# Linear attention in four pieces of 256 tokens, with the next layer's norm and logits between the gathers

### What does this kernel compute?

```python
# third layer: x is layer-normalised first, the result is added to x
phi_q = jax.nn.elu(q) + 1.0
phi_k = jax.nn.elu(k) + 1.0
kv_sum = jnp.cumsum(phi_k * v, axis=1)          # along the tokens of a sequence
context = (phi_q * kv_sum).reshape(B, L, D) * SCALE
return jnp.einsum('bld,ed->ble', context, Wo) + bo
...
# fourth layer, on the normalised x: the choice of experts
logits = x @ gate_w.T
probs = jax.nn.softmax(logits.astype(jnp.float32), axis=-1)
top_w, top_idx = jax.lax.top_k(probs, TOP_K)
top_w = top_w / jnp.sum(top_w, axis=-1, keepdims=True)
```

### What was edited?

The linear attention and the last layer become one program block. The work runs in four pieces of 256 tokens; an odd piece's running sum starts from the last column of the piece before. Gathers alternate between the two tiles of a piece. After a piece's output, its norm, turning and logits for the last layer follow in the same piece, between the adds of the next piece's gathered rows. The choice of experts is made once for the first three pieces and once for the last. ScalarE computes both parts of the features; the output bias becomes a product of a row of ones with the bias. Some tiles are shared.

```diff
+LIN_AT = (0, 512, 256)
+LG = 1280
+NQ = 4
+GQ = (N // P // NQ) * 6
+W = N // NQ
+QT = NT // NQ
...
-            return (g % NT, g // NT) if g < NG else ((g - NG) // (K0 - 2), 2 + (g - NG) % (K0 - 2))
+            q, r = divmod(g - NG, 2 * (K0 - 2))
+            return (g % NT, g // NT) if g < NG else (2 * q + r % 2, 2 + r // 2)
...
-                    for g in range(NG):
-                        add_gathered(g)
-                    for t in range(HT):
-                        gathered(t)
-                    dve.wait_ge(s_acc0, NG + HT * (K0 - 2))
-                    dve.wait_ge(s_lw, 16 * 8)
-                    dve_norm(dve, link, 2, xn, range(HT))
-                    gathered(HT)
-                    gathered(HT + 1)
-                    window(0, 0)
-                    gathered(HT + 2)
-                    window(0, 1)
-                    gathered(HT + 3)
-                    dve.wait_ge(s_acc0, NT * K0)
-                    dve_norm(dve, link, 3, xn, range(HT, NT))
-                    window(1, 0)
-                    window(1, 1)
-                    add_outputs(0)
-                    add_outputs(1)
-                    dve.wait_ge(s_xl, NT)
...
+                    def turn(j, src, q):
+                        pe.wait_ge(s_xn, 2 * NT + QT * (j + 1))
+                        pe.wait_ge(s_xnT, 12 + j - 1)
+                        for k in range(KT):
+                            for t in range(QT):
+                                c = (QT * k + t) * P
+                                ins = nc.tensor.transpose(misc[:, j % 2, c:c + P],
+                                                          src[:, QT * q + t, k * P:(k + 1) * P], identf)
+                        ins.then_inc(s_tr, 1)
+
+                    def project_lin(q, mt):
+                        w = 2 * q + mt
+                        if mt == 0:
+                            pe.wait_ge(s_xnT, 12 + at_lin(q) + 1)
+                        if w >= 2:
+                            pe.wait_ge(s_cx, w - 1)
+                        for c in (0, 2, 1):
+                            for k in range(KT):
+                                ins = nc.tensor.matmul(scores[:, mt, LIN_AT[c]:LIN_AT[c] + W],
+                                                       w1[:, c, k, mt * P:(mt + 1) * P],
+                                                       xnT[:, k, q * W:(q + 1) * W],
+                                                       start=(k == 0), stop=(k == KT - 1))
+                        ins.then_inc(s_pr, 1)
+
+                    def out_lin(q):
+                        pe.wait_ge(s_cx, 2 * q + 2)
+                        for t in range(QT * q, QT * (q + 1)):
+                            if t >= 2:
+                                pe.wait_ge(s_xl, t - 1)
+                            to = scores[:, t % 2, 1024:1024 + D]
+                            nc.tensor.matmul(to, ones_row[:], bo[0:1, :], start=True, stop=False)
+                            for k in range(KT):
+                                ins = nc.tensor.matmul(to, ctxT[:, k, t * P:(t + 1) * P], w1[:, 3, k, :],
+                                                       start=False, stop=(k == KT - 1))
+                            ins.then_inc(s_oo, 1)
+
+                    def logits(q):
+                        pe.wait_ge(s_xnT, 12 + at_ffn(q) + 1)
+                        for t in range(QT * q, QT * (q + 1)):
+                            for k in range(KT):
+                                ins = nc.tensor.matmul(scores[:, 1, LG + t * E1:LG + (t + 1) * E1], xnT[:, k, t * P:(t + 1) * P],
+                                                       gate1[:, k, :], start=(k == 0), stop=(k == KT - 1))
+                        ins.then_inc(s_lg, 1)
+
...
+                    for q in range(NQ):
+                        turn(at_lin(q), xl, q)
+                        for mt in range(KT):
+                            project_lin(q, mt)
+                        out_lin(q)
+                        turn(at_ffn(q), xn, q)
+                        logits(q)
...
+                    def features(q, mt):
+                        w = 2 * q + mt
+                        act.wait_ge(s_pr, w + 1)
+                        for x, c in ((0, 0), (1, 2)):
+                            ins = nc.scalar.activation(low[:, mt, x, :], scores[:, mt, LIN_AT[c]:LIN_AT[c] + W], ACT.Relu,
+                                                       bias=nbias[:, c, mt:mt + 1], scale=-1.0)
+                        ins.then_inc(s_re, 1)
+                        act.wait_ge(s_re, 2 * w + 1)
+                        nc.scalar.activation(low[:, mt], low[:, mt], ACT.Exp, scale=-1.0).then_inc(s_ph, 1)
+                        for x, c in ((0, 0), (1, 2)):
+                            ins = nc.scalar.activation(relu[:, mt, x, :], scores[:, mt, LIN_AT[c]:LIN_AT[c] + W], ACT.Relu,
+                                                       bias=bias[:, c, mt:mt + 1])
+                        ins.then_inc(s_re, 1)
+
+                    act.wait_ge(s_nb, 1)
+                    for q in range(NQ):
+                        norm_and_turn(at_lin(q), q)
+                        if q == NQ - 1:
+                            exp_probs(0)
+                        for mt in range(KT):
+                            features(q, mt)
+                        norm_and_turn(at_ffn(q), q)
+                    exp_probs(1)
...
+                    def window(q, mt):
+                        w = 2 * q + mt
+                        dve.wait_ge(s_ph, w + 1)
+                        dve.wait_ge(s_re, 2 * w + 2)
+                        link(nc.vector.tensor_tensor(relu[:, mt], relu[:, mt], low[:, mt], ALU.add))
+                        link(nc.vector.scalar_tensor_tensor(out=kv[:, mt, :], in0=scores[:, mt, LIN_AT[1]:LIN_AT[1] + W],
+                                                            scalar=bias[:, 1, mt:mt + 1], in1=relu[:, mt, 0, :],
+                                                            op0=ALU.add, op1=ALU.mult))
+                        before = cum[:, 0, mt, W - 1:W] if q % 2 else 0.0
+                        link(nc.vector.tensor_tensor_scan(cum[:, q % 2, mt, :], onesf.to_broadcast([P, W]), kv[:, mt, :],
+                                                          before, ALU.mult, ALU.add))
+                        nc.vector.scalar_tensor_tensor(out=ctxT[:, mt, q * W:(q + 1) * W], in0=cum[:, q % 2, mt, :],
+                                                       scalar=SCALE, in1=relu[:, mt, 1, :], op0=ALU.mult,
+                                                       op1=ALU.mult).then_inc(s_cx, 1)
+
+                    def add_outputs(q):
+                        for t in range(QT * q, QT * (q + 1)):
+                            dve.wait_ge(s_oo, t + 1)
+                            nc.vector.tensor_tensor(X[:, t, :], scores[:, t % 2, 1024:1024 + D], X[:, t, :],
+                                                    ALU.add).then_inc(s_xl, 1)
+                        dve.wait_ge(s_xl, QT * (q + 1))
+
+                    def norm_lin(q):
+                        dve.wait_ge(s_acc0, NG + GQ * (q + 1))
+                        dve_norm(dve, link, 2 + at_lin(q), xl, range(QT * q, QT * (q + 1)))
+
+                    def norm_ffn(q):
+                        dve_norm(dve, link, 2 + at_ffn(q), xn, range(QT * q, QT * (q + 1)))
...
+                    for g in range(NG):
+                        add_gathered(g)
+                    gathered(0, 0, GQ)
+                    norm_lin(0)
+                    for q in range(1, NQ):
+                        gathered(q, 0, 4)
+                        window(q - 1, 0)
+                        gathered(q, 4, 7)
+                        window(q - 1, 1)
+                        gathered(q, 7, 10)
+                        add_outputs(q - 1)
+                        norm_ffn(q - 1)
+                        gathered(q, 10, GQ)
+                        norm_lin(q)
+                    select(0)
+                    window(NQ - 1, 0)
+                    window(NQ - 1, 1)
+                    add_outputs(NQ - 1)
+                    norm_ffn(NQ - 1)
+                    select(1)
...
+                    for g in range(NG, NT * K0):
+                        t, k = gather_at(g)
+                        pool.wait_ge(s_acc0, g - NG + 1)
...
```

More of the change, by code:

```diff
@@ L1497, in sbf, with at_lin, at_ffn @@
                 return ffn.enter_context(nc.sbuf_tensor(name, shape, dt))
+            xl = sbf("xn_lin", [P, NT, D])
+            low = sbf("low", [P, 2, 2, W])
+            relu = sbf("relu", [P, 2, 2, W])
+            kv = sbf("kv", [P, 2, W])
+            cum = sbf("cum", [P, 2, 2, W])
+            ctxT = sbf("ctxT", [P, KT, N])
+            ones_row = sbf("ones_row", [1, P])
+            nbias = sbf("minus_bias", [P, 3, KT])
+            s_re, s_nb = sem("lin_relu"), sem("minus_bias_ready")
+            s_pr, s_ph, s_cx, s_oo, s_xl = (
+                sem("lin_projected"), sem("lin_phi"), sem("lin_context"),
+                sem("lin_out"), sem("lin_added"))
```

(137 more changed lines are left out.)

### Where does the old version spend its time?

One profiled execution on the slowest core, in us unless ns is written; L12 is line 12 of the kernel. 1 busy time (PEld: TensorE's weight loads), 2 busy tenths in 40 slices (PEclk: granted clock), 3 DMA queues, 4 the chain that ended last, 5 costly groups with the idle time before them and its releaser, 6 DMA issues. The chain is left out here.

```text
span 1100.1 us, 16801 instructions
## 1 busy us (share of the span) xinstructions
PE 723.0 (66%) x6078; PEld 519.0 (47%) x6079; DVE 562.1 (51%) x1575; ACT 291.0 (26%) x478; POOL 231.2 (21%) x248
## 2 busy tenths in 40 slices
PE   4867297687767758740447999994042641999980
PEld 2434274364355436440346999994021330566650
DVE  6977885985897772356002333332447550233332
ACT  1014224443442543210112444441012210111100
POOL 5002102111111110006770000005775005000005
PEclk9988589888988966955668999998556765999995
DMA  3970006304232801059538888884232002011113
GB/s 125 152 109 29 1 3 184 51 10 130 75 40 94 325 2 49 9 175 417 194 133 278 286 297 289 289 288 144 72 100 58 0 3 93 30 48 48 43 33 114
DMA packets 71264, 132.53 MB, mean 120 GB/s; under 512 B 11425, under 2 KB 35361, under 8 KB 70177
## 3 DMA queue, kind: packets, MB, share of 16 engines
q1 hardware_dynamic: 59168, 96.92, 29.9%
q0 software_dynamic: 7680, 20.98, 5.9%
q10 hardware_dynamic: 4352, 13.77, 3.3%
HBM read 77.18 MB, written 54.26 MB: 119 GB/s over the span
## 5 line engine op out<-in xcount | busy, mean ns | idle before, releaser
L1140 PE MATMUL scores<-wgu,zero 128*128 128x192 f32 x512 | 101.4, 345 | 2.6 <-DMA wd<-in_wd 2.6
L1241 DVE TENSOR_TENSOR val<-sel,scores 128x192 f32<-128x192 f32 x64 | 22.7, 354 | 150.7 <-ACT sel L1283 150.7
L649 DVE TENSOR_REDUCE block_maxima<-scores 128x10 f32<-128x1280 f32 x64 | 92.3, 1486 | 9.6 <-PE scores L348 8.6
L844 ACT ACTIVATE E<-scores 128x1280 f32<-128x1280 f32 x64 | 77.2, 1238 | 56.8 <-PE scores L359 32.4
L1140 PEld LDWEIGHTS scores<-wgu,zero 128*128 128x128 f32 x512 | 88.7, 204 | 3.0 <-DMA wd<-in_wd 3.0
L1624 PE MATMUL scores<-w,xgT 128*128 x184 | 88.9, 607 | 0.3 <-issue 0.3
L1297 POOL DMA_INDIRECT expert_rows<-xn_moe,scatter_slots x64 | 62.5, 977 | 115.0 <-DVE gather_slots L1217 95.8
L1133 PE MATMUL misc<-cf,xg 128*128 128x128 f32 x256 | 42.2, 290 | 66.8 <-DMA xg<-expert_rows 66.8
L1274 ACT COPY zero<-misc 128x512 f32<-128x512 f32 x64 | 37.5, 586 | 136.2 <-PE misc L1133 136.2
L956 POOL TENSOR_SCALAR_AFFINE_SELECT E<-E 128x256 f32<-128x256 f32 x64 | 27.1, 447 | 210.1 <-ACT E L844 210.0
L1133 PEld LDWEIGHTS misc<-cf,xg 128*128 128x128 f32 x256 | 33.6, 149 | 75.1 <-DMA xg<-expert_rows 37.7
(11 more groups left out here) (238 smaller groups left out, 1481.5 us busy)
## 6 DMA issues: line engine op xcount, KB each, us to landing
expert_rows<-zero SPq DMA_DIRECT2D x32, 512.0 KB, 6.3
xg<-expert_rows SPq DMA_DIRECT2D x64, 256.0 KB, 3.4
expert_outputs<-xnT SPq DMA_DIRECT2D x64, 256.0 KB, 3.0
wgu<-in_wgu SPq DMA_DIRECT2D x32, 384.0 KB, 3.7
w<-in_w ACTq DMA_DIRECT2D x8, 1024.0 KB, 16.5
wd<-in_wd SPq DMA_DIRECT2D x32, 192.0 KB, 3.9
w<-in_w ACTq DMA_DIRECT2D x8, 512.0 KB, 19.1
split_heads<-E SPq DMA_DIRECT2D x8, 384.0 KB, 4.3
```

The lines of the kernel that those rows point to most:

```text
L649: nc.vector.tensor_reduce(bm[:, c, h, :], scores[:, slot, 0:WIDE].rearrange("p (a n) -> p a n", n=P), AX.X, ALU.max).then_inc(s_fd, 1)
L844: nc.scalar.activation(to[:, h, :], scores[:, k % 2, 0:WIDE], ACT.Exp, scale=SCALE).then_inc(s_fa, 1)
L1140: ins = nc.tensor.matmul(scores[:, j % 2, t * 2 * F0:(t + 1) * 2 * F0], xgT[:, j % 2, k, t * P:(t + 1) * P], wgu[:, j // GE, j % GE, k, :] ...
```

### What were the times without the change?

| what | before |
|---|---|
| median of the runs | 1101.18 us |
| the profiled execution, its span | 1102.02 us, 1100.1 us |
| PE, DVE, ACT, POOL busy | 723.0, 562.1, 291.0, 231.2 us |
| gathers in the block (L1380) | x48, busy 55.2 us, mean 1150 ns, idle before them 22.5 us, of which 13.4 us is issue |
| adds of gathered rows (L1436) | x64, busy 29.7 us, mean 484 ns |
| 772 to 812 us | granted clock 0.50, DVE busy 19.24 us of 40, POOL 31.10 us, PE 0 |
| 845.4 to 905.1 us | granted clock 0.70, PE busy 33.10 us of 59.7, DVE 32.10 us, ACT 12.87 us, POOL 0 |

### What happened to the run time?

The kernel now needs 1.2% more time.

The changed kernel takes 1113.28 us, the median of ten runs (1111.78 to 1117.61), against 1098.89 us for the kernel before: a ratio of 1.0124, interval 1.0102 to 1.0146, some 14 us slower. The time lies above the predicted range of 1093 to 1110 us.

The account below looks back on a forecast made before the run. Taken as bounds: GpSimd's gathers and, behind the last, a chain through VectorE, TensorE and ScalarE. The last norm some 26 us later and the chain about 26 us shorter gave no change: 1102 us, range 1093 to 1110.

Parts of the forecast that it names:

- the pieces would be serial on VectorE: On VectorE, the next piece's last adds and norm stand behind this piece's windows, outputs and second norm.
- The size of a period: Time of one piece in the serial order, with a 1.28 us table load: 25 to 28 us, not 17.
- the output of a piece: Outputs behind the second window, estimated by halved durations at 2.6 to 5.6 us.
- The low end of the forecast: The lower figure for the outputs of a piece, 2.6 us of 2.6 to 5.6 us.
- The second window: Second window of a piece's linear attention, put at 18.5 us after the norm's start.
- a norm of 256 tokens: Norm of one piece, estimated by halved durations at 2.2 us.
- Behind the last norm: Chain from the last piece's norm to the slots: 32 to 35 us, where it was 59.6 us.
- The saving there: Shortening of the chain behind the last gather, from the last piece's norm to the slots: about 26 us.
- The balance: Last norm at 869 to 878 us, some 26 us later, against about 26 us shorter: slots at 901 to 912.
- The strongest way to the slower side: TensorE staying at 1.2 GHz in every piece, output tiles 1.7 us, periods 28 us: about 1109 us; no separate chance.
- The whole slower side: The case that the changed kernel is slower than before, beyond half a per cent: chance 0.25.

### Why was the prediction wrong?

The main cause of the measured loss is the order of the work on VectorE: the next piece's norm stands behind this piece's output and its norm for the last layer. Each of the first three pieces is therefore a chain of about 29 us through VectorE, TensorE and ScalarE, though twelve gathers take 17 us (1.15 us each and 0.28 us of issue in the kernel before), and the last norm starts 37.3 us later, counted from the start of the block, to save 23.1 us behind it. With the same work, but the output and the second norm moved behind the next piece's norm, the kernel took 1092.52 us instead of 1113.28, below the 1098.89 us of the kernel before.

- That the pieces would be serial on VectorE, and longer than their gathers, was forecast, and right. The last gather is issued 36.5 us before the last norm, and a piece with no gather in flight takes 28.5 us like the others (28.46 against 29.85 and 29.75).
- The size of a period was the step that failed: 25 to 28 us were forecast, 29.35 measured in the mean, three times over. The mis-sized term is the output of a piece (two tiles of 128 tokens), forecast at 2.6 to 5.6 us. It measured 6.9 us from the end of the second window at 809.72 us to the end of the second addition at 816.61 us. Two things are in it. The low end of the forecast needs the high clock, since at 1.2 GHz two tiles take 3.4 us even without the bias; but TensorE waits 7 us for the windows just before the outputs, and every output tile ran at 1.2 GHz. And the bias product of one row, which was not in any row of before, takes 1.14 us per tile, more than half of the 2.01 us of the two full products behind it. The rows of the first piece, and the window of its output with a granted clock of 0.50:

```profile
809.30 0.42 DVE L1693 SCALAR_TENSOR_TENSOR ctxT<-cum,relu 128x256 f32<-128x256 f32 x1
...
809.78 1.21 PE L1511 MATMUL scores<-bo,ones_row 1*128 1x256 f32 x2 [7.00 <-DVE ctxT L1693]
...
810.92 2.08 PE L1513 MATMUL scores<-w_lin,ctxT 128*128 128x256 f32 x4
...
812.93 1.22 PE L1511 MATMUL scores<-bo,ones_row 1*128 1x256 f32 x2
813.03 0.42 DVE L1700 TENSOR_TENSOR X<-scores,X 128x256 f32<-128x256 f32 x1 [2.12 <-PE scores L1513]
...
816.19 0.42 DVE L1700 TENSOR_TENSOR X<-scores,X 128x256 f32<-128x256 f32 x1 [2.73 <-PE scores L1513]
```

```profile
809.78:816.15 6.37, 6.37 (x12) 3.33 (x12) 1.56 (x4) 0.00 (x0) 4.85 (x6) 0.50 0.32 96
```

- Taken singly, each half of that is worth about 10 us: without the bias product the kernel took 1102.96 us, with 14 added products per piece that keep TensorE busy ahead of the outputs 1103.11 us. Neither brings back the whole loss; both together were not run.
- The second window was forecast 18.5 us after the norm's start; it ended after 19.7, 19.7 and 18.4 us. That term was nearly right, and so was a norm of 256 tokens: 2.2 us forecast, 2.28 measured for the last layer's. Moving this norm alone behind the next piece's norm gave back 5.6 us.
- Behind the last norm 32 to 35 us were forecast and 36.4 measured. The terms given for it add up to more than was written: 18.5 to the second window, 2.6 to 5.6 for the outputs and 12.3 for the rest are 33.4 to 36.4 us. Measured were 17.4, 6.9 and 12.2 us, so the output was again the term that was too small. The saving there, 26 us in the forecast, was 23.1.
- The balance was drawn too favourably as well: a last norm at 869 to 878 us instead of 845.5 is 24 to 33 us later, 28 in the middle, and not the 26 that were set against 26 saved. That is about 2 us of the miss.
- The strongest way to the slower side was named: TensorE at 1.2 GHz in every piece, with periods of 28 us and 1109 us. It is what happened for the outputs (the projections did get to the high clock in part, the granted clock of a period is 0.61 to 0.62), and the bias product added to it. The whole slower side was given only 0.25. In the kernel before the granted clock behind the last norm was 0.70, but there TensorE had 12.3 us of projections in a row, in place of 6.9 to 8.1 us in the changed one; and even there the outputs, after a wait of 9.08 us, began at 0.50 (874.4 to 878.2 us).

On the clock, the Trainium skill, "TensorE: Matmul & The Clock Gate", section "Loop structure matters more than you think", says that in a loop with a long DMA wait before every matmul the matmuls run cold, that is, at the lower clock. Here the wait is for VectorE and not for a DMA, and this trace agrees: after a wait of 7.0 us an output tile took 3.15 us at a granted clock of 0.50, and 1.68 us at 1.00 where added products filled the wait.

On the bias product, the Trainium skill, on the same page, section "Why this matters for your kernels", says that a single product over 32 rows takes as long as one over 128. For a single row this trace comes out alike: an f32 product is two instructions in the trace, and one of them takes 0.57 us in the bias product (two in 1.14 us), beside 0.50 us in the products over 128 rows (four in 2.01 us), both at 1.2 GHz.

### What carries over to other kernels?

Cutting a stage into pieces shortens what is left behind the last piece, but it pays only if the pieces delay the last one by less than that. Here the last piece began 37.3 us later, for 23.1 us saved. With the output and the second norm moved behind the next piece's norm it began 17.1 us later, for 22.9 us saved, and the kernel was faster than before, though a period of 22.6 us is still longer than the 17 us of twelve gathers. On an engine that works in program order, as VectorE does in these traces, add up the whole chain between one piece's first step and the next one's, waits included, and put steps that wait for another engine behind the next piece's first step. Half as much data did not give half the time here: 26.6 us from norm to output for 256 tokens (789.98 to 816.61 us) with the bias product, against 37.3 us for 512 in the kernel before (845.48 to 882.74 us).

### What did the runs show that was not expected?

- A product with a single row on the contracted side cost as much as a full one: 1.14 us against 1.00 us. The two full products behind it took 2.01 us, a whole tile without it 1.71, and leaving out all eight made the kernel 10.3 us faster.
- Useless products made the kernel faster: 14 of them per piece, in a wait of 7 us, brought the output tile from 3.15 to 1.68 us and the kernel from 1113.28 to 1103.11 us.
- VectorE was not slowed by the gathers that GpSimd starts beside it: a window's four operations took 2.39 us with gathers being started (803.83 to 806.22 us) and 2.39 us with none left (862.06 to 864.45 us). It is the starts of the gathers on GpSimd that were longer there, 1.48 and 1.87 us beside the first piece's windows instead of 1.01 us; why is not shown.
